# Causal attention over four batches: where the next batch's key projection, the Fourier pieces and the square roots of the layer norm stand in the order of work

## The diff under test

The two norms of a batch go through `norm_moments`, `inverse_root` and `norm_tiles` in place of `token_norm`, with two tiles for the root in turn; the operations on VectorE are the same (`norm_tiles` takes a number of tiles and gets all of them). In the list of jobs, `k` of batch b + 1 now stands between `u2` and `ar` of batch b, and the Fourier pieces stand ahead of `v`, `kt`, `a` and `s`. ScalarE takes the root of norm one ahead of its first copy of `u`, where it stood in the midst of the copies of `o`; the root of norm two ahead of its first copy of the next `q`; the exponential of q ahead of its first copy of `k`, and that of k ahead of `ar`. VectorE completes `low` and `joined` of both q and k of the next batch ahead of `lagged`. SyncE's order is as it was.

```diff
--- before.py
+++ after.py
@@ -113,6 +113,26 @@
     for t in range(NT):
         ins = dve.tensor_scalar(dst[:, t, :], src[:, t, :], mv[:, t, 0:1], root[:, t:t + 1], ALU.subtract, ALU.mult)
     step(ins)
+
+
+def norm_moments(dve, step, src, stats, mv, ve, eps, s_var):
+
+    for t in range(NT):
+        ins = dve.bn_stats(stats[:, t, :], src[:, t, :])
+    step(ins)
+    for t in range(NT):
+        ins = dve.bn_aggr(mv[:, t, :], stats[:, t, :])
+    step(ins)
+    step(dve.tensor_scalar(ve, mv[:, :, 1], eps, None, ALU.add))
+    dve.sem_inc(s_var, 1)
+
+
+def norm_tiles(dve, step, src, dst, mv, root, tiles):
+
+    for t in range(tiles):
+        ins = dve.tensor_scalar(dst[:, t, :], src[:, t, :], mv[:, t, 0:1], root[:, t:t + 1], ALU.subtract, ALU.mult)
+    if tiles:
+        step(ins)
 
 
 def first_layers(nc, A, x, x_chan, records, meta, mid, out):
@@ -1750,7 +1770,7 @@
         lst = st.sb("lst", [P, NT, 6])
         lmv = st.sb("lmv", [P, NT, 2])
         lve = st.sb("lve", [P, NT])
-        lrt = st.sb("lrt", [P, NT])
+        lrt = [st.sb(f"lrt{i}", [P, NT]) for i in range(2)]
         lsc = st.sb("lsc", [P, NT])
         ps = [st.psum(f"ps{i}", [P, 512]) for i in range(8)]
         s_const = st.sem("const")
@@ -1778,18 +1798,24 @@
             n = {"s": -(-(NT - 1) // PB), "o": -(-NT // PB)}.get(kind, NG)
             return [(kind, b, g, "dve" if kind in ("v", "a", "s", "ar") else "act") for g in range(n)]
 
-        jobs = part_of("u", 0) + part_of("q", 0)
+        def pieces_of(b, i):
+            return [("f", b, 4 * i + j, "act") for j in range(4)]
+
+        jobs = part_of("u", 0) + part_of("q", 0) + part_of("k", 0) + [("phi", 0, j, "act") for j in range(2)]
         for b in range(BATCH):
-            for i, kind in enumerate(("k", "v", "kt", "a")):
+            for i, kind in enumerate(("v", "kt", "a")):
+                if b:
+                    jobs += pieces_of(b - 1, i)
                 jobs += part_of(kind, b)
-                if b:
-                    jobs += [("f", b - 1, 4 * i + j, "act") for j in range(4)]
-                elif i == 0:
-                    jobs += [("phi", 0, j, "act") for j in range(2)]
+            if b:
+                jobs += pieces_of(b - 1, 3)
             jobs += part_of("s", b) + part_of("o", b)
             if b + 1 < BATCH:
                 jobs += part_of("u", b + 1) + part_of("q", b + 1)
-            jobs += part_of("u2", b) + part_of("ar", b)
+            jobs += part_of("u2", b)
+            if b + 1 < BATCH:
+                jobs += part_of("k", b + 1)
+            jobs += part_of("ar", b)
         jobs += [("f", BATCH - 1, j, "act") for j in range(16)]
         NB = len(ps)
         AT = {(kind, b, g): n for n, (kind, b, g, _) in enumerate(jobs)}
@@ -1930,28 +1956,29 @@
             act.wait_ge(s_const, 5 * 16)
 
             def root(kind, b):
-                act.wait_ge(s_var, ROUND[kind, b])
-                act.activation(lrt[:, :], lve[:, :], ACT.Sqrt).then_inc(s_std, 1)
+                k = ROUND[kind, b]
+                act.wait_ge(s_var, k)
+                act.activation(lrt[k % 2][:, :], lve[:, :], ACT.Sqrt).then_inc(s_std, 1)
 
             def exponent(n):
                 act.wait_ge(s_low, n)
                 act.activation(scr, scr, ACT.Exp).then_inc(s_exp, 1)
 
-            root("one", 0)
             for n, (kind, b, g, who) in enumerate(jobs):
+                if g == 0 and kind == "u":
+                    root("one", b)
+                if g == 0 and kind == "q" and b:
+                    root("two", b - 1)
+                if g == 0 and kind == "u2" and b == BATCH - 1:
+                    root("two", b)
                 if g == 0 and kind == "k":
-                    if b == 0:
-                        exponent(1)
-                    else:
+                    exponent(2 * b + 1)
+                    if b:
                         act.wait_ge(s_unitout, b * 32)
-                if g == 0 and kind == "v":
-                    exponent(2 * b + 2)
-                if g == 4 and kind == "o" and b + 1 < BATCH:
-                    root("one", b + 1)
-                if g == 0 and kind == "u2":
-                    root("two", b)
+                if g == 0 and kind == "v" and b == 0:
+                    exponent(2)
                 if g == 0 and kind == "ar" and b + 1 < BATCH:
-                    exponent(2 * b + 3)
+                    exponent(2 * b + 4)
                 if who != "act":
                     continue
                 act.wait_ge(s_job, n + 1)
@@ -1997,14 +2024,20 @@
             dve.wait_ge(s_const, 5 * 16)
             step = Chain(dve, s_dve, s_gate[3])
 
+            def normal(kind, b, dst, done):
+                k, src = ROUND[kind, b], toks[b % 2]
+                norm_moments(dve, step, src, lst, lmv, lve[:, :], 1e-5, s_var)
+                dve.wait_ge(s_std, k)
+                inverse_root(dve, step, lrt[k % 2][:, :], lve[:, :], lsc[:, :])
+                norm_tiles(dve, step, src, dst, lmv, lrt[k % 2], NT)
+                dve.sem_inc(done, 1)
+
             def one(b):
                 dve.wait_ge(s_x[b % 2], 32 * (b // 2 + 1))
-                token_norm(dve, step, s_gate[3], toks[b % 2], fresh, lst, lmv, lve[:, :], lrt[:, :], lsc[:, :], 1e-5, s_var, s_std, ROUND["one", b])
-                dve.sem_inc(s_one, 1)
+                normal("one", b, fresh, s_one)
 
             def two(b):
-                token_norm(dve, step, s_gate[3], toks[b % 2], unit, lst, lmv, lve[:, :], lrt[:, :], lsc[:, :], 1e-5, s_var, s_std, ROUND["two", b])
-                dve.sem_inc(s_two, 1)
+                normal("two", b, unit, s_two)
 
             def low(kind, b):
                 src = q_c if kind == "q" else k_c
@@ -2069,9 +2102,9 @@
             one(0)
             low("q", 0)
             joined("q", 0)
+            low("k", 0)
+            joined("k", 0)
             for b in range(BATCH):
-                low("k", b)
-                joined("k", b)
                 values(b)
                 masked(b)
                 states(b)
@@ -2081,9 +2114,10 @@
                 two(b)
                 if b + 1 < BATCH:
                     low("q", b + 1)
+                    joined("q", b + 1)
+                    low("k", b + 1)
+                    joined("k", b + 1)
                 lagged(b)
-                if b + 1 < BATCH:
-                    joined("q", b + 1)
 
 
 def spectral_products(nc, x_hat, phi_hat, mats, ident, dft_phi, dft_in, dft_out, lag_in, y_raw, y_hat):
```

## The program it belongs to

```
n    = layer_norm(t)                                # "one"
q, k = elu1(n @ Wq + bq), elu1(n @ Wk + bk)         # elu1(z) = max(z, 0) + exp(min(z, 0))
v    = n @ Wv + bv
t    = t + causal(q k^T) v / (causal(q k^T) 1 + 1e-6)
u    = layer_norm(t)                                # "two"
t    = t + sum over lags 0, 1, 2 of shift(u, lag) @ M_u[lag]
x_hat = first Fourier step of u                     # "f", in 16 pieces for each batch
```

## The kernel as it stood

| what | value |
|---|---|
| time, median of 3 runs (lowest, highest) | 8832.22 us (8826.71, 8836.01) |
| the profiled execution's own time | 8827.35 us |
| its span | 8825.5 us |
| stretch from the second norm of batch 0 to that of batch 1 (6899 to 7034 us) | 135.0 us: PE busy 101.56, DVE 90.33, ACT 48.17 |
| the same for the next two batches | 133.0 us each |
| granted clock of TensorE in the first of these stretches | 0.87 of full speed |
| `low` of one batch on DVE (128x4096) | 2.29 us |
| one step of `lagged`, two operations on DVE | 0.69 us each, 0.84 us from start to start |
| one `ar` job on PE, from one to the next | 2.68 us |

### One profiled run, no edit

The page is one execution under the profiler, slowest core; times in us unless marked ns, Lnnn a source line. Parts: engine busy times, 40 slices in busy tenths (PEclk is TensorE's granted clock), DMA queues, the critical chain, the costliest instruction groups (busy, mean ns, idle before and its releaser), DMA issues. The chain is left out here.

```text
span 8825.5 us, 105514 instructions
## 1 busy us (share of the span) xinstructions
PE 2888.6 (33%) x41056; PEld 2142.2 (24%) x41056; DVE 5711.9 (65%) x6547; ACT 1442.1 (16%) x3368; POOL 4482.8 (51%) x4757
## 2 busy tenths in 40 slices
PE   5011001110011101110011001102554777999997
PEld 2000000000001100000011001102333666888884
DVE  6687876878666567878556665665744764555553
ACT  1000000000010000000010001002221333444442
POOL 3777777777777777777777777770000000000000
PEclk8555555555555555555555555556877888999998
DMA  4544364444633343434633343331225233222225
GB/s 101 133 119 121 106 158 125 119 120 119 161 112 111 112 128 111 128 111 120 160 111 112 109 131 111 112 108 41 39 106 154 72 91 83 68 66 65 66 65 190
DMA packets 819969, 965.49 MB, mean 109 GB/s; under 512 B 281588, under 2 KB 640616, under 8 KB 814952
## 3 DMA queue, kind: packets, MB, share of 16 engines
q0 software_dynamic: 221184, 604.27, 23.1%
q1 hardware_dynamic: 569352, 319.94, 14.7%
q10 hardware_dynamic: 29024, 35.26, 1.1%
HBM read 797.09 MB, written 155.62 MB: 108 GB/s over the span
## 5 line engine op out<-in xcount | busy, mean ns | idle before, releaser
L547 POOL DMA_INDIRECT l_rec<-records,l_row x4608 | 4421.0, 959 | 1525.5 <-issue 1401.7
L1134 DVE TENSOR_TENSOR l_rec<-l_rec,l_psv 128x4608 f32<-128x4608 f32 x128 | 634.1, 4954 | 1520.4 <-DMA l_rec<-records,l_row 1519.8
L707 PE MATMUL l_pso<-l_wo,l_att_c 128*128 128x128 f32 x256 | 101.9, 501 | 4461.3 <-DVE l_att_t L1152 4452.0
L707 PEld LDWEIGHTS l_pso<-l_wo,l_att_c 128*128 128x128 f32 x256 | 64.2, 312 | 4525.8 <-DVE l_att_t L1152 4516.1
L2408 DVE COPY l3p_mix<-l3p_ps 128x512 f32<-128x512 f32 x1024 | 659.3, 685 | 582.5 <-PE l3p_ps L2284 582.5
L1152 DVE TENSOR_REDUCE l_att_t<-l_rec 128x128 f32<-128x4608 f32 x128 | 1004.4, 7847 | 4.4
L816 ACT ACTIVATE l_prob<-l_score,l_low 128x9 f32<-128x9 f32 x512 | 148.0, 291 | 5241.2 <-DVE l_low L1138 5241.2
L2370 ACT ACTIVATE l3p_mix<-l3p_ps 128x512 f32<-128x512 f32 x1024 | 557.3, 596 | 667.4 <-PE l3p_ps L2284 667.4
L1135 DVE TENSOR_REDUCE l_psv<-l_rec 128x144 f32<-128x4608 f32 x128 | 635.0, 4961 | 4.4
L1150 DVE TENSOR_TENSOR l_rec<-l_rec,l_psv 128x4608 f32<-128x4608 f32 x128 | 634.1, 4954 | 4.4
L2245 POOL COPY l3p_four<-l3p_fil 128x128 f32 (+1 forms) x64 | 18.7, 293 | 1202.4 <-PE l3p_psm L2337 1201.4
(11 more groups left out here) (359 smaller groups left out, 5446.5 us busy)
## 6 DMA issues: line engine op xcount, KB each, us to landing
l_rec<-records,l_row POOLq DMA_INDIRECT x4608, 2.7
l2b_w<-l_w SPq DMA_DIRECT2D x32, 1024.0 KB, 11.4
records<-l_area SPq DMA_DIRECT2D x48, 512.0 KB, 9.8
l_row<-meta SPq DMA_DIRECT2D x124, 154.0 KB, 2.4
l_x_hat<-l3a_xout ACTq DMA_DIRECT2D x32, 512.0 KB, 4.4
l3p_xin<-l_x_hat SPq DMA_DIRECT2D x128, 128.0 KB, 3.2
l_y_raw<-l3p_yr SPq DMA_DIRECT2D x64, 256.0 KB, 3.7
l3p_yin<-l_y_raw SPq DMA_DIRECT2D x128, 128.0 KB, 3.0
```

What stands on the lines that cost most here:

```text
L547: pool.indirect_dma_start(out=rec[:, r, c % HT, :], out_offset=None, in_=records[b].rearrange("r c d -> r (c d)"), in_offset=bass.Indirect ...
L707: pe.matmul(ps_p, att_c[:, :], wo0_s[:, :], start=True, stop=True).then_inc(s_proj, 1)
L1134: step(dve.tensor_tensor(keys, keys, asked.broadcast_to([P, GROUPS, TAPS * CORNERS, HC]), ALU.mult))
```

## Forecast, written ahead of the run

No engine was taken as full; VectorE's fixed order sets the pace, with waits on ScalarE, TensorE and DMA. 22 + 27 - 1 = 48 us on 8832.2 gave 8880 us, range 8856 to 8896.

## On the chip

New time over old: 1.0066, so slower.

| | kernel before | kernel after |
|---|---|---|
| median (lowest, highest), 8 runs each | 8832.8 us (8826.71, 8839.53) | 8891.5 us (8880.6, 8897.84) |
| ratio, 95% interval | 1 | 1.0066 [1.0055, 1.0077] |
| span of the profiled execution | 8825.5 us | 8881.1 us |
| attention stage, from its first norm to the first VectorE work of the next stage | 589.0 us | 643.9 us |

The change makes the kernel 58.7 us slower, 0.66%. The profiled executions differ by 55.6 us, of which 54.9 lie in the attention stage, so the cause is looked for there.

What follows compares the result with a forecast made beforehand.

Steps and rivals of the forecast that it cites:

- The lags end 11 us later: VectorE between batches: q's join, k's min, exponential and join, then eight lags of 1.68 us, ending near 6939.7, before 6928.7.
- The third piece follows 31.5 us behind the lags and sets the score tiles: First two boundaries: lags release store, next load, third Fourier piece; TensorE's score tiles come 11 us later, 22 us over both.
- The third boundary gains 1 us: Third boundary between batches: no load stands in the chain from lags to third piece, so an estimated gain of 1 us.
- The root of norm one costs 9 us three times: Next batch's first norm: root waits for the last output copy, so its tiles no longer run under the copies; 27 us.
- The other side: Third piece not binding: score tiles about 13 us earlier at three boundaries, 39 less 27, 8820 us; within 0.2%: 0.12, faster: 0.06.

## Looking back

### Why the prediction was right, and which term was mis-sized

The kernel took 8891.5 us where it had taken 8832.8, 0.66% more, and the forecast was 8880 us with a range of 8856 to 8896. **The main cause is a wait in SyncE's order.** The next batch's k now stands ahead of the lags, so the lags end 11.4 us later behind the second norm (10.6 and 10.7 us later at the other two boundaries between batches); they release the store of resid, and that the next load, and the third Fourier piece is loaded behind both. TensorE takes jobs in order and waited 22.5, 22.3 and 10.4 us for that piece at the three boundaries, where it had waited 3.3, 3.1 and 0. Of the 54.9 us that the attention stage got longer, 32 lie there, ahead of the first score tile of each batch, and 25 are the wait of the next batch's first norm for its square root, which ScalarE now takes behind the last copy of the outputs. With the last two of each batch's four loads of Fourier pieces moved ahead of that store and nothing else changed, the kernel after took 8826.1 us, 0.1% less than the kernel before, and the same edit on the kernel before gave 1 to 3 us. These 67 us are more than the 32, since the edit also takes away waits that the kernel before had, and hides most of the root's.

- **The lags end 11 us later: right, with some luck in the terms.** Forecast was an end 11.0 us later by the sum of q's and k's steps and eight lags of 1.68 us; the terms as given add up to 10.6, and 11.4 were measured. Two of them were off and nearly cancel: k's min ended 20.5 us behind the norm and not 19.1, since the copies of k first waited for the store of the norm (1.46 us), and the eight lags took 12.5 us and not 13.4. VectorE's order is what sets the end, as the sum had it. The sum left out a second limit that is nearly as late: with the lags put ahead of k's steps on VectorE they still ended 7.7 us late, because TensorE starts its lag jobs 7.6 us later.
- **The third piece follows 31.5 us behind the lags and sets the score tiles: right at two boundaries.** Measured were 32.1 us at the first, and score tiles 12.1 and 14.3 us later, 26 us in all where 22 were forecast. With the load of the next batch moved behind the pieces, and with it SyncE's wait for the store to land, the gap was 19.8 us and the time 8855.7 us, so the share of the two, about 12 us, is waited for in full. The piece itself came 12.0 and 11.8 us later; the rest of the 14.3 us at the second boundary is in the main TensorE's clock, which the forecast left out. In the kernel before, the eight matmuls of that piece took 1.99 us at a granted clock of 1.00; in the kernel after, behind 22 us of idle time, they took 3.78 us at 0.50, the 1.2 GHz level. At the first boundary there is no such rest, since in the kernel before the same matmuls had already taken 3.49 us, against 3.73. The second boundary, before and after:

```profile
7094.87 1.99 PE L1925 MATMUL l3a_ps<-l3a_xin,l3a_dx 64*128 64x512 f32 x8 [3.08 <-DMA l3a_xin<-l_normal]
```

```profile
7115.00:7137.00 22.00, 0.00 (x0) 0.00 (x0) 0.00 (x0) 3.26 (x7) 0.00 (x0) 0.58 1.01 209
7137.00:7140.80 3.80, 3.76 (x9) 1.31 (x9) 0.00 (x0) 1.08 (x2) 0.00 (x0) 0.50 0.18 42
7140.80:7144.80 4.00, 4.00 (x30) 4.00 (x30) 1.71 (x3) 1.20 (x2) 0.00 (x0) 0.81 0.63 256
7144.80:7149.00 4.20, 4.20 (x39) 4.08 (x40) 3.19 (x6) 0.00 (x0) 0.00 (x0) 1.00 0.02 6
```

  The last four rows are stretches of the kernel after: length, then busy time of PE, weight loads, DVE, ACT and POOL (with the number of instructions), the granted clock, the DMA share and GB/s. While TensorE idled, the DMA engines were busy throughout (share 1.01, 209 GB/s).
- **The third boundary gains 1 us: this term failed.** It lost 4.6 us. The step took the lack of a load in that chain to be enough. But the store alone puts the piece 20.0 us behind the lags, and with the lags ending 41.3 us behind the norm that is 61.3 us, while the transpose of k ahead of the piece is done at 50.9:

```profile
7265.98 3.71 PE L1921 MATMUL l3a_ps<-l3a_id,l3a_k_c 128*128 128x128 f32 x32
7280.11 3.79 PE L1951 MATMUL l3a_ps<-l3a_xin,l3a_dx 64*128 64x512 f32 x8 [10.43 <-DMA l3a_xin<-l_normal]
```

  These rows are from the timeline of TensorE in the kernel after, behind the second norm's end at 7218.8. In the kernel before, the piece started there 58.2 us behind the norm with no wait for DMA. An estimate of what it had to spare: the lags ended 30.6 us behind the norm, and 20.0 us more make 50.6, so 7 to 8 us, less than the 10.7 us by which the lags moved. The first score tile came 5.8 us later: 3.1 us are the piece, and the eight matmuls took 3.79 us and not 1.99. Behind the tile 1.2 us were gained.
- **The root of norm one costs 9 us three times: right.** Measured 8.6, 8.7 and 7.5 us, 25 in all where 27 were forecast. With the root back among the copies of the outputs the kernel took 8867.1 us, 24 less. The forecast took 1.3 us for the table load; the trace has 1.28. The Trainium skill, "ScalarE: Activation LUTs", section "What ACT_TABLE_LOAD costs", gives about 1283 ns for it, and the trace agrees.
- **Sum.** Forecast 22 + 27 - 1 = 48 us; the trace has 26 + 25 + 5 = 56, less 1 at the stage's end. The other 3 to 4 us up to the 58.7 of the medians lie between the profiled execution (8882.9 us) and the median of eight; no run assigns them. Up to the last norm the forecast is 8 us short: 5.6 us at the third boundary and 4 at the first two, less 2 in the root.
- **The other side came near in its number, by other terms.** It said 8820 us if the piece did not bind: score tiles 13 us earlier at each of three boundaries, 39 us in all, less the root's 27. With the pieces loaded first and nothing else changed the time was 8826.1 us, but the tiles came 12.1, 10.6 and 7.5 us earlier than in the kernel before, 30 us in all; the root was waited for in the first batch only (9.5 us), and the next two waited 8.5 and 9.8 us for their tokens instead. That these come near 12 us in sum is in part luck. With the root put back as well the time was 8816.3 us, about 15 us less than the kernel before with the same loads (8831.6 us). So what is left of the change is worth something once these two waits are gone; how much of it is k's earlier place, and how much the new places of the pieces and of the other root, no run parts.

### What to carry to other kernels

When work is placed ahead of a step that signals a transfer, follow the signal through the issuing queue to the job that waits for the last transfer in it. Here TensorE already waited 3 us for that transfer; it then came 12 us later while TensorE was ready for it 7 us sooner, and that made 22 us of idle TensorE. Check each boundary of its own, also the one with the shorter chain; that it doesn't bind before says nothing on how near it is. And a move of transfers that removes a wait has to be priced for what it pushes back: here the next batch's tokens came 9 us late and took back nearly all that the same edit could have given the kernel before.

### What was not expected

Loading the last two Fourier pieces ahead of the store was worth 67 us on one kernel and 1 to 3 us on the other, with the same transfers. Its new wait for the next batch's tokens (8.51 us in the one trace, 9.63 in the other) also hid the 9 us of the root, so that two edits worth 24 and 67 us alone gave 75 together.

At the second boundary the wait cost more than its length: after 22 us without a matmul TensorE ran the next eight at 1.2 GHz (granted clock 0.50, 3.78 us for 1.99). The granted clock was 0.81 in the 4 us behind them and 1.00 in the next 4.2. At the third, behind 10.4 us without a matmul, the eight took 3.79 us where they had taken 1.99. Where the kernel before had slow matmuls in the same place already, as at the first boundary (3.49 us behind 3.3 us of idle time), little was added (3.73 us).
